# A fused attention, shared feed-forward and expert kernel on one core: routing logits of all groups ahead of the shared products, and the experts moved from behind batch 2 to behind batch 1

## Chip, cores and metric

One core of one Trainium2 chip. The metric is the device time of one execution in microseconds (us), lower is better. "PE" is TensorE, "DVE" VectorE, "ACT" ScalarE, "POOL" GpSimd and "SP" SyncE, which here issues the DMAs.

## What is computed

Input x is (4, 1024, 128). The reference, cut to what matters:

```python
xn = layernorm(x)
q, k = xn @ w_q, xn @ w_k                        # 64 wide
attn = softmax(causal(q @ k.T / 8)) @ (xn @ w_v1) @ w_v2
logits = xn @ w_router.T                         # 16 experts, top 1
score = sigmoid(logits) * onehot(argmax(logits))
expert = sum over e: (up_e * silu(gate_e)) @ down_e      # inputs score * xn, 256 wide
shared = (silu(xn @ w_gate.T) * (xn @ w_up.T)) @ w_down.T
out = x + attn + shared + expert
```

## The kernel before

Everything is written out by hand: each engine has its own list of calls, and semaphores order them across engines. An engine takes its list strictly in order, so a wait holds all that stands behind it. The 4096 tokens are 32 tiles of 128, in 8 groups of 4 tiles (`g`), two groups per batch (`b`, 4 batches).

**Stage one** handles the groups. For a group: layernorm statistics on DVE (`statistics`, L503, to `statistics_5`), the power -0.5 on POOL (`rsqrt`, L381), normalization into `rows` (DVE for groups 0 to 2, L537; POOL for 3 to 7, L429), transposition on PE (`transpose_x`, L1193), a copy and a rounded copy on ACT (`keep_xt`, L938 and L943), the low part on DVE (`xt_lo`, L544), logits and values in one product (`project_logits`, L1202, kept by ACT L948), q and k (`project_qk`, L1174 to L1176, kept by ACT L953), gate and up of the shared layer in two halves c (`gate_up`), the activation on ACT (`gate`, L958), the product on DVE (`hidden`, L551), and the down product (`down`, L1231), which DVE adds to `res` (`add_shared`, L557). All products in "high and low" form are three matmuls. In the loop of before, each turn takes the logits, q/k and the transposes of the next group around gate_up of the group before.

**Routing.** `choose` (four parts, the last is L588) makes a onehot per batch on DVE. After the last one `sum_tiles`, `count`, `place_experts`, `rank` and `place_tokens` give each token a slot in a list sorted by expert, padded to 128 (48 tiles, worked on in 24 pairs). POOL writes the 32 row tiles of `rows` to `scratch` in HBM by indirect DMA (L445), four in flight, and between them computes the low halves of 4 of the 16 experts' weights (`weights_lo`, L420); DVE does the other 12 (L662), ACT the high ones (`weights_hi`, L967). `scratch` has first been filled by SP from a blank row (L300).

**Attention.** Per batch 8 row tiles of scores (`scores`, L1339 to L1342), row maximum on DVE (L768), exponential on ACT (L1041), transposes in 12 steps (`transposes`, L1358; two PSUM tiles `mid` in turn), their copies on ACT (`keep_pt`, L1055), weighing with the values (`weigh`, L1375), the mixed tile kept (L1060 or L788), and the output product (`outputs`, L1399), added by DVE (L797). Before a batch, its q and k are loaded into both halves of a raw tile by four DMAs (`load_raw`, L288 and L289) and split into high and low parts. The calls of neighbouring batches are interleaved on PE.

**Experts.** SP reads the rows of a pair of slot tiles (`load_rows`, L317); PE transposes them (`transpose_rows`, L1317), ACT and DVE make the high and low part (L1047, L898), PE multiplies (L1174 to L1176), ACT and DVE apply silu, score and product (L1123, L876), PE transposes (L1497) and multiplies down (L1508), ACT keeps the result (L1133), and POOL scatters each of the 47 tiles to `y_rows` (L474). Between scatters POOL splits the keys of the next batch, first 304 columns, then 18 at a time (L453, L457). ACT loads another function table when it changes between exponential and silu (L990). The pairs come after batch 2's first half on PE; batch 3 follows them, with the rest of batch 2. At the end SP reads `y_rows` back, POOL and DVE add it (L486, L782), and SP stores.

## Time and profile before

| | us |
|---|---|
| three runs | 219.58, 214.93, 217.81 (median 217.81) |
| profiled execution | 216.53 |
| its span, first to last instruction | 214.7 |
| granted TensorE clock, mean | 0.996 of full |
| busy: PE 200.7, DVE 151.3, POOL 139.2, ACT 127.6 | of 214.7 |
| DMA moved | 28.38 MB |

The span is what the rows show; the execution has 1.8 us around it. A busy time says how long an engine had an instruction, not that it ran at its peak. What decides is in which places PE, the fullest, has nothing to do, and what it waits for there: a view in order of time gives a pause in brackets ahead of the row that ends it, with the engine that released it.

### The profile page before, as it was taken

The numbers are of one execution on the slowest core, as the hardware profiler recorded it, in microseconds if no ns is written. First come the engines' busy times: TensorE is split into PE (matmuls) and PEld (weight loads), VectorE is DVE, ScalarE is ACT, GpSimd is POOL, SyncE is SP. The second block draws the span as 40 slices with busy tenths as digits, with TensorE's granted clock in tenths as the row PEclk, the third lists the DMA queues.
The fourth block names the chain that finished last, engine by engine and source line by source line (L and its number), as shares of the span: only waits on it lengthen the run. The fifth ranks groups of instructions, "written<-read, shape, count | busy, mean of one in ns | idle before, by whom it ended". The sixth has DMA issues, their size and how long they took to land.

```text
span 214.7 us, 4543 instructions
## 1 busy us (share of the span) xinstructions
PE 200.7 (93%) x1289; PEld 161.8 (75%) x1289; DVE 151.3 (70%) x361; ACT 127.6 (59%) x302; POOL 139.2 (65%) x234
## 2 busy tenths in 40 slices
PE   4999999999999999999889999999999999978991
PEld 4787888888787666576556799999999999856661
DVE  2996969969789796889364767766766666734572
ACT  2375886776567876877457366544455445753750
POOL 3466693960088888787750069898898989985400
PEclk9999999999999999999999999999999999999998
DMA  5999999996018119216535413333322331000896
GB/s 154 300 369 344 237 272 188 146 181 290 3 50 221 50 37 216 71 37 154 144 64 54 56 46 88 87 81 82 97 69 83 84 84 36 22 0 0 264 339 186
DMA packets 33335, 28.38 MB, mean 132 GB/s; under 512 B 8835, under 2 KB 29450, under 8 KB 32672
## 3 DMA queue, kind: packets, MB, share of 16 engines
q1 hardware_dynamic: 30784, 23.85, 46.0%
q0 software_dynamic: 2528, 4.24, 6.4%
q8 instruction: 12, 0.20, 0.4%
q14 instruction: 11, 0.09, 0.1%
HBM read 14.36 MB, written 10.50 MB: 116 GB/s over the span
## 4 chain that ended last, share of the span: by engine, by line
PE 82%; DVE 5%; issue 3%; ACT 2%; POOL 2%; DMA 1%; another core or an unknown queue 1%; DVEq 0%; ACTq 0%
PE acc L1508 10%; PE mid L1358 8%; PE big L1174 8%; PE big L1176 8%; PE big L1175 7%; PE acc L1375 6%; PE acc L1231 6%; PE mid L1497 5%; PE big L1342 5%; PE big L1339 5%; PE acc L1399 3%; PE mid L1202 2%; PE mid L1317 2%; PE acc L1193 2%; POOL rows L429 2%
## 5 line engine op out<-in xcount | busy, mean ns | idle before, releaser
L474 POOL DMA_INDIRECT y_rows<-y,slot_info x47 | 47.4, 1009 | 22.6 <-ACT y L1133 14.6
L445 POOL DMA_INDIRECT scratch<-rows,slot x32 | 33.3, 1041 | 21.0 <-DVE slot L714 12.5
L768 DVE TENSOR_REDUCE negmax<-big 128x1 f32<-128x128 f32 (+7 forms) x32 | 23.9, 753 | 15.2 <-PE big L1342 6.3
L1055 ACT COPY pt<-mid 128x512 f32<-128x512 f32 (+3 forms) x48 | 21.9, 482 | 16.6 <-PE mid L1358 13.1
L869 DVE COPY eht<-mid 128x512 f32<-128x512 f32 (+1 forms) x24 | 16.3, 680 | 19.3 <-PE mid L1497 11.9
L1133 ACT COPY y<-acc 128x256 f32<-128x256 f32 (+1 forms) x24 | 8.8, 368 | 32.4 <-issue 16.6
L1041 ACT ACTIVATE prob<-big,negmax 128x128 f32<-128x128 f32 (+7 forms) x32 | 23.8, 746 | 4.3 <-DVE negmax L768 2.5
L1508 PEld LDWEIGHTS acc<-wed,eht 128*128 128x128 f32 x188 | 24.4, 191 | 1.8
L1508 PE MATMUL acc<-wed,eht 128*128 x188 | 24.8, 274 | 0.0
L1358 PE MATMUL mid<-identf,prob 128*128 128x128 f32 x144 | 22.5, 278 | 2.2 <-issue 1.9
L876 DVE SCALAR_TENSOR_TENSOR eh<-esg,slot_info,big 128x256 f32<-128x256 f32 x47 | 20.5, 477 | 3.2 <-ACT esg L1123 2.8
L1358 PEld LDWEIGHTS mid<-identf,prob 128*128 128x128 f32 x144 | 16.5, 141 | 7.8 <-issue 5.4
L1123 ACT ACTIVATE esg<-big,slot_info 128x256 f32<-128x256 f32 x47 | 19.9, 478 | 2.7 <-PE big L1176 2.1
L1174 PE MATMUL big<-weh,xeh 128*128 x47 | 20.5, 436 | 0.0
L1339 PE MATMUL big<-k_hi,q_hl 128*128 128x512 f32 (+3 forms) x48 | 18.5, 385 | 1.8 <-issue 1.8
L1375 PE MATMUL acc<-pt,vr_all 128*64 128x512 f32 (+3 forms) x80 | 17.9, 501 | 0.9 <-ACT pt L1055 0.9
L1342 PE MATMUL big<-k_lo,q_hl 128*128 128x512 f32 (+3 forms) x48 | 18.6, 393 | 0.0
L1176 PE MATMUL big<-weh,xel 128*128 x47 | 18.6, 395 | 0.0
L1175 PE MATMUL big<-wel,xeh 128*128 x47 | 18.4, 390 | 0.0
L429 POOL TENSOR_SCALAR rows<-res,ln,ln 128x128 f32<-128x128 f32 x20 | 17.9, 904 | 0.5
L381 POOL TENSOR_TENSOR ln<-ln,minus_half 128x4 f32<-128x4 f32 x8 | 8.4, 1057 | 10.8 <-DVE ln L530 10.8
L1231 PE MATMUL acc<-ws_raw,h 128*128 128x128 f32 x112 | 14.2, 277 | 0.1
(145 smaller groups left out, 459.1 us busy)
## 6 DMA issues: line engine op xcount, KB each, us to landing
we_raw<-w_gate_up SPq DMA_DIRECT2D x4, 1024.0 KB, 10.4
scratch<-blank SPq DMA_DIRECT2D x1, 3120.0 KB, 29.2
xe<-scratch SPq DMA_DIRECT2D x24, 130.0 KB
q_raw<-qk_all SPq DMA_DIRECT2D x8, 256.0 KB
k_raw<-qk_all SPq DMA_DIRECT2D x8, 256.0 KB
wed<-w_down SPq DMA_DIRECT2D x1, 2048.0 KB, 33.3
expert_out<-y_rows SPq DMA_DIRECT2D x8, 256.0 KB, 4.2
out<-res SPq DMA_DIRECT2D x7, 256.0 KB, 4.0
```

The lines of the kernel that those rows point to most:

```text
L445: pool.indirect_dma_start(scratch, bass.IndirectOffsetOnAxis(ap=slot[:, t:t + 1], axis=0), rows[:, t, :], None).then_inc(row_sent[t % FLY] ...
L474: pool.indirect_dma_start(y_rows, bass.IndirectOffsetOnAxis(ap=slot_info[:, t, 0:1].bitcast(U32), axis=0), y[p % NY][:, t % 2, :], None, b ...
L768: dve.tensor_reduce(negmax[:, i:i + 1], buf[:, at:at + (i + 1) * P], AX.X, ALU.max, negate=True).then_inc(max_ready, 1)
L1174: pe.matmul(dst, wh, mh, start=True, stop=False)
L1175: pe.matmul(dst, wh, ml, start=False, stop=False)
L1176: return pe.matmul(dst, wl, mh, start=False, stop=True)
L1231: last = pe.matmul(acc[u][:, cols], (h if g < NG - 1 else h_last)[c][:, cols], ws_raw[:, DOWN0 + c * P:DOWN0 + (c + 1) * P], start=c == 0, ...
L1339: pe.matmul(dst, q, k_hi[:, k0:k1], start=True, stop=False)
L1342: last = pe.matmul(dst, q, k_lo[:, k0:k1], start=False, stop=True)
L1358: last = pe.transpose(mid[n % 2][:, r * P:(r + 1) * P], prob[g * GT + r][:, kb * P:(kb + 1) * P], identf[:, :])
L1375: pe.matmul(acc[g][half:half + KD, c0:GC], flat(vr_all[:, b * BT + kb:b * BT + kb + 1, 0:KD]), pt[n % PTS][:, c0:GC], start=kb < 2, stop=T ...
L1508: last = pe.matmul(acc[0][:, v * P:(v + 1) * P], eht[q][:, v, c, :], flat(wed[:, bass.ds(e[v], 1), c * P:(c + 1) * P]), start=c == 0, stop ...
```

## The change

- Stage one on PE: transposes and logits of groups 3 to 7 are moved forward, so that all logits are out after the first half of gate_up(2). The transposed group is kept in `qk_all` (where q and k later overwrite it) instead of one shared tile, and `xt_hi` is a step of its own. DVE computes statistics of batches 2 and 3 and all choices early; ACT normalizes groups 4 and 6 (`shift`, `minus_mean` are new), POOL 3, 5 and 7. The score is computed once for all tiles.
- Counting, ranking and the slots come around gate_up(3), and the row transfers right behind; each is followed by a weight piece of 64 columns (32 pieces instead of 16 of 128).
- SP loads all of x first, then the weights of experts 12 to 15, then fills `scratch` (two rows per piece), then loads q and k of batch 0 and the other weights.
- The experts stand between batch 1 and batch 2. What interleaved batch 2 with batch 1 is gone; batches 2 and 3 are interleaved after the experts as batches 0 and 1 are. The keys that POOL splits are batch 2's; batch 3's are split by DVE, and its q and k are loaded after that. POOL adds four returned groups, DVE four.

On PE, ahead of the first expert product. Before (`prob` are exponentials, `pt` their transposed copies, `mixed` the mixed tile, `xe` the expert's rows):

```order
L1358 MATMUL mid<-identf,prob_128 128x128
L1358 MATMUL mid<-identf,prob_124 128x128
L1317 MATMUL big<-identf,xe_92 128x128 x2
L1375 MATMUL acc<-pt_132,vr_all 64x128
L1375 MATMUL acc<-pt_129,vr_all 64x512
L1375 MATMUL acc<-pt_130,vr_all 64x512
L1317 MATMUL mid<-identf,xe_95 128x128 x2
L1399 MATMUL acc<-wv_59,mixed_133 128x128 x4
L1358 MATMUL mid<-identf,prob_126 128x128
L1358 MATMUL mid<-identf,prob_127 128x128
L1358 MATMUL mid<-identf,prob_128 128x128
L1358 MATMUL mid<-identf,prob_124 128x128
L1302 TENSOR_LOAD step_experts
```

and now:

```order
L1395 MATMUL mid<-identf,prob_128 128x128
L1395 MATMUL mid<-identf,prob_124 128x128
L1354 MATMUL big<-identf,xe_93 128x128 x2
L1412 MATMUL acc<-pt_130,vr_all 64x384
L1395 MATMUL mid<-identf,prob_124 128x128
L1412 MATMUL acc<-pt_131,vr_all 64x256
L1412 MATMUL acc<-pt_132,vr_all 64x128
L1354 MATMUL mid<-identf,xe_96 128x128 x2
L1339 TENSOR_LOAD step_experts
L1204 REGISTER_ALU
L1204 ISA
L1204 MATMUL big<-weh,xeh_136 128x512
```

Batch 2's transposes (`prob_126` to `prob_124` with `mixed_133`) no longer stand between the two row transposes and the experts; in their place is the end of batch 1, down to its last weighing (64x128), which now stands right ahead of the second row transpose.

On POOL, at the first row transfers. Before (`wel` are the low weights):

```order
L381 TENSOR_TENSOR ln_80<-ln_79,minus_half 128x4
L429 TENSOR_SCALAR rows<-res,ln_74,ln_80 128x128 x4
L445 DMA scratch<-rows,slot 6144x130 x2
L420 TENSOR_TENSOR wel<-we_raw,weh 128x128
L445 DMA scratch<-rows,slot 6144x130 x2
L420 TENSOR_TENSOR wel<-we_raw,weh 128x128
```

and now:

```order
L394 TENSOR_TENSOR shift<-minus_mean,rstd 128x4
L443 TENSOR_SCALAR rows<-res,minus_mean,rstd 128x128 x4
L459 DMA scratch<-rows,slot 6144x130
L433 TENSOR_TENSOR wel<-we_raw,weh 128x64
L459 DMA scratch<-rows,slot 6144x130
L433 TENSOR_TENSOR wel<-we_raw,weh 128x64
L459 DMA scratch<-rows,slot 6144x130
```

One transfer, one piece of half the width, instead of two transfers and one piece.

On PE, at score tile 4 of the batch that follows the experts (`k_hi` and `k_lo` the keys, `eht` the last expert's hidden rows). Before:

```order
L1358 MATMUL mid<-identf,prob_127 128x128
L1358 MATMUL mid<-identf,prob_128 128x128
L1358 MATMUL mid<-identf,prob_124 128x128
L1339 MATMUL big<-k_hi,q_hl 128x512
L1342 MATMUL big<-k_lo,q_hl 128x512
L1339 MATMUL big<-k_hi,q_hl 128x128
L1341 MATMUL big<-causal,identb 128x128
L1342 MATMUL big<-k_lo,q_hl 128x128
L1358 MATMUL mid<-identf,prob_128 128x128
L1358 MATMUL mid<-identf,prob_124 128x128
L1508 REGISTER_ALU x2
L1508 ISA
```

and now:

```order
L1376 MATMUL big<-k_hi,q_hl 128x512
L1379 MATMUL big<-k_lo,q_hl 128x512
L1376 MATMUL big<-k_hi,q_hl 128x128
L1378 MATMUL big<-causal,identb 128x128
L1379 MATMUL big<-k_lo,q_hl 128x128
L1532 REGISTER_ALU x2
L1532 ISA
L1532 MATMUL acc<-wed,eht_145 128x128
L1532 ISA
L1532 MATMUL acc<-wed,eht_145 128x128
L1376 MATMUL big<-k_hi,q_hl 128x512
L1379 MATMUL big<-k_lo,q_hl 128x512
```

The transposes of batch 2 ahead of tile 4 and behind it are gone; the scores stand between expert downs alone.

The diff, cut to its core (calls in the order tables shown in part):

```diff
-            for b in range(B - 1):
-                if b < B - 2:
-                    load_x(b + 2)
-                load_weights(b)
+            load_x(2)
+            load_x(3)
+            load_weights(B - 1)
+            sp.wait_ge(blanked, 3)
+            sp.dma_start(scratch.rearrange("(t p v) r -> p t v r", p=P, v=2),
...
-            sp.wait_ge(blanked, 3)
-            sp.dma_start(scratch.rearrange("(t p) r -> p t r", p=P),
-                         blank[:, None, :].to_broadcast([P, NS, ROW])).then_inc(scratch_blank, 16)
+            for b in range(B - 1):
+                load_weights(b)
+            sp.wait_ge(scratch_blank, 16)
...
+            sp.wait_ge(q_lo_ready, 2 * (B - 2) + 2)
+            sp.wait_ge(k_lo_ready, FIRST + 2 * (B - 2) + 2)
+            load_raw((B - 1) * S)
...
+            def rsqrt(b):
+                t = slice(b % 2 * BT, (b % 2 + 1) * BT)
+                pool.wait_ge(var_ready, b + 2)
+                pool.tensor_tensor(rstd[:, t], var[:, :], minus_half[:, :], ALU.pow).then_inc(rstd_ready, 2)
+
+            def shifts(b):
+                t = slice(b % 2 * BT, b % 2 * BT + GT)
+                pool.wait_ge(rstd_ready, 2 * b + 2)
+                pool.tensor_tensor(shift[:, t], minus_mean[:, t], rstd[:, t], ALU.mult).then_inc(shift_ready, 1)
...
             for b in range(1, B):
-                for u in range(2):
-                    rsqrt(b, u)
-                    if b > 1 or u:
-                        normalize(2 * b + u)
+                rsqrt(b)
+                if b > 1:
+                    shifts(b)
+                normalize(2 * b + 1)
...
             for t in range(NT):
                 if t >= FLY:
                     pool.wait_ge(row_sent[t % FLY], 16 * (t // FLY))
                 pool.indirect_dma_start(scratch, bass.IndirectOffsetOnAxis(ap=slot[:, t:t + 1], axis=0),
                                         rows[:, t, :], None).then_inc(row_sent[t % FLY], 16)
-                if t % 2 and t // 2 < PIECES - BEHIND:
-                    weights_lo(t // 2)
-            for n in range(PIECES - BEHIND, PIECES):
-                weights_lo(n)
+                weights_lo(t)
...
             normalize(2)
-            to_score(0)
             top_logit(1)
+            batch_statistics(2)
+            hidden(0, 1)
+            xt_lo(2)
+            batch_statistics(3)
+            hidden(1, 0)
+            top_logit(2)
             dve.wait_ge(const_made, CONSTS)
-            choose(0, 0)
-            xt_lo(2)
-            choose(0, 1)
-            hidden(0, 1)
...
+            for part in range(4):
+                choose(0, part)
+            xt_lo(3)
+            add_shared(0)
+            top_logit(3)
+            for part in range(4):
+                choose(1, part)
...
-            hidden(NG - 3, 0)
             sum_tiles(0)
             sum_tiles(1)
-            hidden(NG - 3, 1)
+            hidden(2, 0)
             place_experts()
-            to_score(NG - 1)
-            add_shared(NG - 4)
+            to_score()
+            hidden(2, 1)
+            add_shared(1)
+            xt_lo(5)
             place_tokens()
-            hidden(NG - 2, 0)
+            hidden(3, 0)
+            add_shared(2)
+            weights_lo(0)
+            hidden(3, 1)
+            xt_lo(6)
...
+            row_max(2, 3, 4, 5, 6, 7)
+            split_k_hi(3, 0)
+            split_q_lo(3, 0)
+            split_k_lo(3, 0)
+            split_k_hi(3, 1)
+            row_max(3, 0)
+            split_k_lo(3, 1)
+            sums(2)
+            row_max(3, 1, 2)
+            split_q_lo(3, 1)
             row_max(3, 3, 4, 5)
+            add_attention(2, 0)
+            row_max(3, 6, 7)
             keep_mixed(2, 1)
-            row_max(3, 6, 7)
+            add_returned(DVE_ORDER[0])
             add_attention(2, 1)
...
+            keep_xt(5)
+            normalize(6)
+            keep_logits(5)
+            gate(1, 1)
+            keep_xt(6)
+            xt_hi(4)
+            keep_qk(3)
+            keep_logits(6)
+            keep_xt(7)
+            gate(2, 0)
+            keep_logits(7)
...
+            weights_hi(0)
+            weights_hi(1)
+            gate(3, 1)
+            keep_qk(5)
+            xt_hi(6)
+            split_q_hi(0, 0)
...
+            keep_pt(1, 6, 7, 8, 9, 10)
             rows_hi(0, 0)
             load_table(ACT.Silu)
+            keep_pt(1, 11)
             rows_hi(1, 1)
-            keep_pt(2, 7)
...
+            split_q_hi(3, 0)
+            keep_pt(2, 3)
+            exp(2, 7)
+            split_q_hi(3, 1)
+            keep_pt(2, 4, 5)
...
-            gate_up(1, 0, lambda: transpose_x(2))
-            for g in range(2, NG - 2):
-                project_logits(g)
-                project_qk(g)
-                if g > 2:
-                    gate_up(g - 1, 0)
-                transpose_x(g + 1)
-                down(g - 2)
-                gate_up(g - 1, 1)
+            transpose_x(2)
+            gate_up(1, 0)
+            project_logits(2)
+            transpose_x(3)
+            project_qk(2)
+            project_logits(3)
+            transpose_x(4)
+            down(0)
+            project_logits(4)
+            transpose_x(5)
+            gate_up(1, 1)
+            project_logits(5)
+            transpose_x(6)
+            project_qk(3)
+            project_logits(6)
+            transpose_x(7)
+            gate_up(2, 0)
+            project_logits(7)
+            down(1)
+            gate_up(2, 1)
...
+            project_qk(4)
+            count()
+            gate_up(3, 0)
+            rank()
+            down(2)
+            gate_up(3, 1)
+            for g in range(5, NG):
+                project_qk(g)
+                gate_up(g - 1, 0)
+                down(g - 2)
+                gate_up(g - 1, 1)
...
+            weigh(1, 2, 3)
+            transposes(1, 5, 6)
             outputs(1, 0)
+            transposes(1, 7)
+            weigh(1, 4, 5)
+            transposes(1, 8)
+            weigh(1, 6)
             transposes(1, 9)
-            scores(2, 4, 5)
-            weigh(1, 6, 7, 8, 9)
+            weigh(1, 7, 8)
             transposes(1, 10)
-            scores(2, 6)
+            transpose_rows(0, 0)
+            weigh(1, 9)
             transposes(1, 11)
-            transposes(2, 0)
-            scores(2, 7)
-            transposes(2, 1, 2)
             weigh(1, 10, 11)
-            weigh(2, 0, 1, 2)
...
-            transposes(2, 5, 6)
-            transpose_rows(0, 0)
-            weigh(2, 3, 4, 5)
             transpose_rows(1, 1)
-            outputs(2, 0)
-            transposes(2, 7)
...
             down(NP - 2, 0, e_before)
-            transposes(2, 9)
-            scores(3, 4)
-            transposes(2, 10)
+            scores(2, 4)
             _, e_before = ahead.pop()
             down(NP - 1, 1, e_before)
-            transposes(2, 11)
+            scores(2, 5)
+            transposes(2, 0)
+            scores(2, 6)
+            transposes(2, 1)
+            scores(2, 7)
+            transposes(2, 2, 3)
+            weigh(2, 0, 1, 2, 3)
+            transposes(2, 4, 5)
+            scores(3, 0, 1, 2)
+            transposes(2, 6)
+            scores(3, 3)
+            transposes(2, 7, 8)
+            weigh(2, 4, 5)
+            outputs(2, 0)
+            scores(3, 4)
...
-            transposes(3, 3)
-            weigh(3, 0, 1, 2, 3)
-            transposes(3, 4, 5)
+            transposes(3, 3, 4)
+            weigh(3, 2, 3)
+            transposes(3, 5)
             outputs(3, 0)
...
-LOW_PIECE = 128
-PIECES = 16
-BEHIND = 4
+LOW_PIECE = 64
+PIECES = 32
```

## Rows read from the trace of the kernel before

**Rows 1.** The page: span, busy time of TensorE, and its granted clock.
```profile
span 214.7 us, 4543 instructions
...
PE 200.7 (93%) x1289; PEld 161.8 (75%) x1289; DVE 151.3 (70%) x361; ACT 127.6 (59%) x302; POOL 139.2 (65%) x234
...
PEclk9999999999999999999999999999999999999998
```

**Rows 2.** PE timeline: its pauses (start us, us, engine line op, [pause <-releaser]).
```profile
19.88 0.50 PE L1174 MATMUL mid<-xth,wsh 128*128 128x512 f32 x1 [0.42 <-DVE xtl L544]
...
106.60 0.44 PE L1358 MATMUL mid<-identf,prob 128*128 128x128 f32 x2 [0.99 <-issue]
...
109.40 0.92 PE L1375 MATMUL acc<-pt,vr_all 128*64 128x384 f32 x4 [0.92 <-ACT pt L1055]
...
189.58 0.47 PE L1339 MATMUL big<-k_hi,q_hl 128*128 128x512 f32 x1 [1.40 <-issue]
...
197.42 0.44 PE L1358 MATMUL mid<-identf,prob 128*128 128x128 f32 x2 [0.87 <-issue]
```

**Rows 3.** PE timeline: starts of stretches that the change moves.
```profile
62.11 1.05 PE L1231 MATMUL acc<-ws_raw,h 128*128 128x128 f32 x8
...
65.62 0.39 PE L1339 MATMUL big<-k_hi,q_hl 128*128 128x512 f32 x1
...
76.00 0.30 PE L1339 MATMUL big<-k_hi,q_hl 128*128 128x128 f32 x1 [0.36 <-issue]
...
91.51 0.71 PE L1358 MATMUL mid<-identf,prob 128*128 128x128 f32 x5
...
116.22 0.48 PE L1174 MATMUL big<-weh,xeh 128*128 x1
...
203.16 1.04 PE L1358 MATMUL mid<-identf,prob 128*128 128x128 f32 x8
```

**Rows 4.** Groups of instructions by line (busy us, mean ns | idle before).
```profile
L588 DVE TENSOR_TENSOR onehot<-hot_sel,hot_first 128x128 bf16<-128x128 f32 x4 | 3.0, 748 | 0.1
...
L381 POOL TENSOR_TENSOR ln<-ln,minus_half 128x4 f32<-128x4 f32 x8 | 8.4, 1057 | 10.8 <-DVE ln L530 10.8
...
L429 POOL TENSOR_SCALAR rows<-res,ln,ln 128x128 f32<-128x128 f32 x20 | 17.9, 904 | 0.5
...
L457 POOL TENSOR_TENSOR k_lo<-k_raw,k_hi 128x18 fp32r<-128x18 f32 (+1 forms) x41 | 9.9, 241 | 0.1
```

**Rows 5.** POOL timeline: first, 25th and last row transfer, first scatter, last key piece.
```profile
58.74 1.57 POOL L445 DMA_INDIRECT scratch<-rows,slot  x1 [12.49 <-DVE slot L714]
...
98.74 0.96 POOL L445 DMA_INDIRECT scratch<-rows,slot  x1 [0.30 <-issue]
...
106.62 0.96 POOL L445 DMA_INDIRECT scratch<-rows,slot  x1 [0.30 <-issue]
...
124.82 1.01 POOL L474 DMA_INDIRECT y_rows<-y,slot_info  x1 [14.24 <-ACT y L1133]
...
189.24 0.24 POOL L457 TENSOR_TENSOR k_lo<-k_raw,k_hi 128x18 fp32r<-128x18 f32 x1
```

**Rows 6.** Tile view of wel, 0 to 214.7 us (ns min/median/max).
```profile
L420 POOL TENSOR_TENSOR wel<-we_raw,weh x16: 454/473/783, 61.6 to 108.8; 128x128 fp32r<-128x128 f32 x16
```

**Rows 7.** SP timeline: issues of the fill, a raw load, the first rows.
```profile
20.14 0.47 SPq L300 DMA_DIRECT2D scratch<-blank  x1
...
79.91 0.46 SPq L288 DMA_DIRECT2D q_raw<-qk_all  x1
...
109.10 0.90 SPq L317 DMA_DIRECT2D xe<-scratch  x2
```

**Rows 8.** ACT timeline: the table load before the experts.
```profile
114.37 1.28 ACT L990 ACT_TABLE_LOAD   x1
```

**Rows 9.** Windows of 27 to 48 and 88 to 92 us (busy us; PEclk, DMA share, GB/s).
```profile
27.00:48.00 21.00, 20.53 (x134) 17.95 (x133) 17.43 (x49) 15.50 (x32) 15.49 (x17) 1.00 1.23 190
...
88.00:92.00 4.00, 4.00 (x29) 2.61 (x27) 3.94 (x7) 3.03 (x7) 3.50 (x4) 1.00 0.11 35
```

460 lines of the change are left out of this document (204 added, 256 removed).

## Prediction

> **What bounds the kernel now.** I read the page first: TensorE (PE) is busy 200.7 of 214.7 us, at the full granted clock until the last slice [rows 1]. So the first question is not which engine is full but where PE stands still, and the PE timeline answers that: each row that starts after a pause names it in brackets. After the start-up only a handful of pauses exceed 0.4 us [rows 2]: 0.42 in the shared stage, 0.99 and 0.92 before the experts, 1.40 after them and 0.87 in the last batch. Everything else is matmuls back to back. The change neither adds nor removes PE work that costs anything (the same products, transposes and outputs in another order), so the result is a difference of pauses, and each piece of the new order must be priced by the stretch of the old trace that has the same pattern. The marks for that are the starts in [rows 3]: stage one ends at 62.11, batch 0's score tile 4 starts at 65.62, batch 1's scores at 76.00, batch 1's transposes 3 and 4 at 91.51, the first expert product at 116.22, batch 3's transposes 6 and 7 at 203.16, and the program ends 11.5 us after those.
>
> **Stage one (before: to 62.11).** The same eight groups. Transposes and logits of groups 3 to 7 move forward, between the pieces of groups 1 and 2; their inputs need VectorE (DVE) statistics of batches 2 and 3 early. I walked the new order by hand with durations of the same operations. DVE puts two whole statistics blocks (8 statistics at a spacing near 0.2 us plus seven small operations, 2.7 us each) ahead of the low parts of groups 2 and 3, and four choice blocks, each of some 1.65 us, whose last operation is the 0.75 us one [rows 4]. PE then waits about 0.2 us at group 1's q/k, 0.75 at group 2's, 0.4 each at the logits of group 6 and at down(5), 0.25 at gate_up(3): 2.0 us, which is what stage one lost before as well (the 0.42 of [rows 2] and several pieces below it). My walk ends at 61.6; I take -0.3 us. ScalarE (ACT) takes over the normalization of groups 4 and 6 from GpSimd (POOL), whose form costs 0.9 us a tile against four of ACT's in about 1.1; POOL's one rsqrt over 8 columns replaces two over 4 at 1.06 each: not seen in 8 columns, so between 1.06 and 2.1, hidden behind PE's gate_up(1,0) either way. Bounds for the stage: -1.5 (no pause left) to +4 (rivals below).
>
> **Rows.** The slots are ready at about 40.9 on this walk, so the first row transfer starts near 42.0 rather than 58.74 [rows 5]. Of before, 24 transfers and 12 half-expert pieces took from 58.74 to 98.74, 1.67 us a transfer. Now each transfer has a piece of 64 columns behind it in place of a 128 piece (0.47 us in the median, up to 0.78, [rows 6]) behind every second; half a piece each plus one more pause between kinds, less one between transfers, leaves about 1.68. The last ends at 42.0 + 31 x 1.68 + 1.0 = 95.1. SyncE (SP) issued the first read of the rows 1.5 us after the last transfer's end (106.62 + 0.96 against 109.10, [rows 5, 7]); with about 2.3 us to land the first rows are there at 98.9.
>
> **Up to the experts.** From 62.11 to 91.51 PE's order is that of before. Then batch 2's scores, transposes and weighings (which filled the waits for batch 1) are gone. What is left to the first expert product is 8.75 us of PE work: 22 transposes of batch 1 at 0.11 and those of 4 row tiles, ten weighings (0.5 us where 512 wide), one group of outputs. Two waits come on top. outputs(1,0) follows the transposes of steps 5 and 6 at once, while ACT must first copy step 5 and then the mixed tile: 0.85 us. And the last weighing needs step 11's copy, which stands on ACT behind the first rows' conversion and the table load of 1.28 us [rows 8] plus its use: 1.6 us. The removed waits of 0.99 and 0.92 [rows 2] thus have two successors of about the same size. In all 11.2 us, against 24.7 before: the experts start 13.5 us earlier. Rows are wanted at 99.6 and are there at 98.9. Bounds: 8.75 with no wait at all; above, every us by which the rows are late.
>
> **In the experts** PE works without a pause in either, about 66 us. POOL is the slower one there: 47 scatters with key pieces from 124.82 to the last key piece at 189.24 [rows 5]. PE's 1.40 wait at 189.58 [rows 2] is this: score tile 4 needs the second half of the low keys. The same pieces now belong to batch 2, the distance from experts' start to last piece (73.2 us) stays, and PE comes 0.8 us sooner since two groups of transposes no longer stand before it: it waits 2.2 in place of 1.4, and score tile 4 starts at the same distance.
>
> **After the experts.** Before, 13.6 us from 189.58 to 203.16. Now two batches stand there. From score tile 4 of batch 2 to the scores of batch 3 the pattern is batch 0's: 65.62 to 76.00 is 10.4, less two half downs of 0.9, plus the last expert's down of 0.45: 9.05. Here batch 3's raw q and k are loaded only once batch 2's low keys exist. Such a load was issued at 79.91 [rows 7] and the queues were nearly empty from 88 on [rows 9]: at most 8 us, I take 7. ACT's conversion then sits in front of the copy and of the last exponential that PE wants: +0.5. Then batch 1's pattern, 76.00 to 91.51, 15.5 us without a pause, and 3.0 for transposes 3 to 5, weighings 2 and 3, and outputs(3,0) with 0.2 of waiting. Sum 28.1, so +14.5 (bounds 13.8 to 16). Behind it the tail of 11.5 us is unchanged; the returned rows are added earlier, but DVE waited for PE there already.
>
> **Sum.** -0.3 - 13.5 + 14.5 = +0.7 us on the profiled execution of 216.53: 217.2. That execution is 1.3 us below the median of the three runs (217.81; 214.93 to 219.58), so the scatter of the runs is larger than the effect; I leave the figure unshifted and let the range's top carry it.
>
> **A rule on transfers.** The fill of the scratch rows goes from pieces of 520 bytes to 1040. In 27 to 48 us, when it moved, the queues carried 190 GB/s and were full [rows 9]. I assume that pieces twice as long need some 13 us in place of 20. The Trainium skill (DMA: Bandwidth & Descriptors, Specifications) has transfers at line rate from 512 bytes on, which would leave nothing to gain from 1040; the 190 GB/s at 520 bytes speaks against it.
>
> **Rivals.**
> 1. Faster, PE without holes: the waits that I set in front of outputs(1,0), the last weighing and score tile 4 don't appear (ACT gets ahead, POOL runs faster with fewer pieces beside it). 217.2 - 0.85 - 1.6 - 2.2 = 212.5. For it: full clock, and ACT has less to do around 90 than before. Against: two of the three are fixed by order within ACT's and POOL's own queues. 0.17.
> 2. Slower, rows late: if a 64 column piece costs as much as a 128 one (fixed cost), the period is 1.85, the last transfer ends 5.3 us later and the experts start 4.6 later: 221.8. It decides from the moment at which the last transfer ends after 95.8. Against: the key pieces of 18 columns, one of 304 among them, take 0.24 in the mean [rows 4]. 0.12.
> 3. Slower, weights late: the fill stands ahead of three of four weight loads on SP, where it was behind them (issued at 20.14, [rows 7]). If it needs its 20 us as before, experts 0 to 3 land near 45; ACT wants them at 39.7 and stands, gate(3,1) behind it, down(3) on PE 2.8 us late: 220.0. 0.10. It is also what the Trainium skill's 512 byte rule would give.
> 4. Slower, DVE as stage one's bound: POOL's 13 pieces beside DVE's loaded stretch from 42 to 60. If each holds a DVE operation by its own 0.35, DVE loses 4.5 and has 2 to spare: 219.7. The Trainium skill (SBUF — State Buffer, SBUF: two separate sides) has a GpSimd operation that reads SBUF and a DVE operation with two SBUF inputs block each other for a whole operation; the spread of [rows 6], 0.45 to 0.78 for one shape, agrees with it. Chance 0.06.
>
> **How the numbers follow.** Forecast 0.55, rivals as given. A measurement of this kernel tells some 2% (4.4 us) from no change. Over 2% faster takes most of rival 1 and a little of the forecast's scatter: 0.13. Over 2% slower: rival 2 and part of 3: 0.13. The range reaches from rival 1's edge, 213.0, to rival 2, 221.8.
>
> **What would show it.** First row transfer between 41 and 44; last one before 96; first expert product at 102 to 103.5 with a pause of 1 to 2 us just before on ACT's table load; score tile 4 of batch 2 after a pause near 2 us; batch 3's scores 9 to 10 us behind it; stage one's end within 1 us of 62. Wrong, if PE stands over 1 us anywhere in stage one, if the first transposes of rows wait for a load, or if the experts start before 100.

## The result, and the profile after

The changed kernel is slower: 222.75 us in the median of 10 runs (222.33 to 224.07) against 216.04 (214.72 to 220.87, 10 runs) before on the same chip, a ratio of 1.032 (95% interval 1.028 to 1.037). The forecast was 217.2, no difference, with 221.8 as the upper end. The profiled execution took 222.27 us with a span of 220.5.

The page, against [rows 1]: PE is busy 4.3 us longer for the same products, and two slices, from 176.4 and from 187.4 us, fall to 6 and 7 tenths; the clock row has a 7 in the slice from 181.9.

```profile
span 220.5 us, 4536 instructions
...
PE   4898999999889999989899999999999969799994
...
PEclk9999999999999999999999999999999997999999
```

The PE timeline has the pauses and marks that answer to [rows 2] and [rows 3] (start us, us, engine line op, [pause <-releaser]):

```profile
21.05 0.50 PE L1204 MATMUL mid<-xth,wsh 128*128 128x512 f32 x1 [0.93 <-DVE xtl L558]
...
58.37 2.02 PE L1258 MATMUL acc<-ws_raw,h 128*128 128x128 f32 x16 [0.94 <-DVE h L565]
...
63.76 0.50 PE L1204 MATMUL big<-xth,wsh 128*128 128x512 f32 x1 [0.63 <-DVE h L565]
...
65.26 1.05 PE L1258 MATMUL acc<-ws_raw,h 128*128 128x128 f32 x8
...
78.63 0.30 PE L1376 MATMUL big<-k_hi,q_hl 128*128 128x128 f32 x1
...
94.14 0.71 PE L1395 MATMUL mid<-identf,prob 128*128 128x128 f32 x5
...
97.18 1.35 PE L1436 MATMUL acc<-wv,mixed 64*128 64x128 f32 x8 [0.73 <-ACT mixed L1090]
...
105.83 0.43 PE L1412 MATMUL acc<-pt,vr_all 128*64 128x128 f32 x2 [0.56 <-ACT pt L1085]
...
106.92 0.49 PE L1204 MATMUL big<-weh,xeh 128*128 x1 [0.29 <-issue]
...
179.97 0.47 PE L1376 MATMUL big<-k_hi,q_hl 128*128 128x512 f32 x1 [1.90 <-issue]
...
189.11 1.12 PE L1412 MATMUL acc<-pt,vr_all 128*64 128x256 f32 x4 [0.78 <-ACT pt L1085]
...
191.75 0.30 PE L1376 MATMUL big<-k_hi,q_hl 128*128 128x128 f32 x1
...
210.47 1.04 PE L1395 MATMUL mid<-identf,prob 128*128 128x128 f32 x8
```

With these marks the forecast can be laid beside the trace, stretch by stretch:

| stretch (us) | before | forecast | after | error |
|---|---|---|---|---|
| start to stage one's end | 62.11 | 61.8 | 65.26 | +3.5 |
| to the first expert product | 54.11 | 40.6 | 41.66 | +1.1 |
| to score tile 4 behind the experts | 73.36 | 73.4 | 73.05 | -0.3 |
| to transposes(3,6,7) | 13.58 | 28.1 | 30.50 | +2.4 |
| to the end of the span | 11.54 | 11.5 | 10.04 | -1.5 |

Two stretches are over 2 us too long, stage one and the one behind the experts. The DVE timeline of stage one shows who holds PE in the first (columns as above):

```profile
15.89 1.17 DVE L551 TENSOR_SCALAR rows<-res,minus_mean,rstd 128x128 f32<-128x128 f32 x4 [0.82 <-POOL rstd L389]
...
21.69 1.65 DVE L514 BATCH_NORM_STATS2 stats<-res 128x6 f32<-128x128 f32 x8 [0.70 <-POOL rstd L389]
...
56.20 1.42 DVE L658 TENSOR_TENSOR wel<-we_raw,weh 128x512 fp32r<-128x512 f32 x2
57.55 0.67 DVE L565 TENSOR_TENSOR h<-sg,big 128x512 f32<-128x512 f32 x1
...
61.70 1.41 DVE L658 TENSOR_TENSOR wel<-we_raw,weh 128x512 fp32r<-128x512 f32 x2
63.03 0.67 DVE L565 TENSOR_TENSOR h<-sg,big 128x512 f32<-128x512 f32 x1
```

PE's pauses at 58.37 and 63.76 end as the hidden products at 57.55 and 63.03 are there, and each of these stood behind two weight pieces with DVE working without a gap. At the front DVE itself waited twice for POOL's power over 8 columns:

```profile
13.91 1.95 POOL L389 TENSOR_TENSOR rstd<-ln,minus_half 128x8 f32<-128x8 f32 x1 [1.21 <-DVE ln L543]
...
43.41 1.19 POOL L459 DMA_INDIRECT scratch<-rows,slot  x1 [14.24 <-DVE slot L710]
...
96.63 0.99 POOL L459 DMA_INDIRECT scratch<-rows,slot  x1 [0.17 <-issue]
```

Behind the experts there is something that no pause in brackets tells. The timeline of all engines around 187 us:

```profile
186.84 0.49 PE L1395 MATMUL mid<-identf,prob 128*128 128x128 f32 x3
...
188.65 1.23 DVE L776 TENSOR_REDUCE negmax<-big 128x1 f32<-128x1024 f32 x1 [2.29 <-remote]
...
188.69 0.37 ACT L1085 COPY pt<-mid 128x256 f32<-128x256 f32 x1 [1.20 <-PE mid L1395]
```

The score of tile 7 ended at 187.0 in PE's records and its transposes by 187.3, and DVE and ACT had nothing else to do. Yet both began within 0.04 us of each other at 188.7, 1.3 to 1.6 us late. I call this a late signal; in the whole trace the median distance from the end of a matmul to the start of what waits for it is 0.01 us. PE's records look as if it had gone on. That two engines get its signals late at the same moment is why I read this as PE standing; no row tells a PE that stood from one whose signals alone were held back. And before that, in 181 to 184.4 us, PE ran at the lower of its two levels of clock. Windows of 181 to 185 us (PE, PEld, DVE, ACT, POOL busy; PEclk, DMA share, GB/s):

```profile
181.00:183.00 2.00, 2.00 (x9) 1.59 (x9) 0.79 (x1) 1.05 (x3) 1.39 (x3) 0.50 0.83 189
183.00:185.00 2.00, 2.00 (x10) 1.69 (x10) 0.96 (x1) 0.86 (x2) 1.58 (x2) 0.66 1.02 273
```

Some executions, most of all of the kernel before, run some per cent longer at a lower mean clock and are left out of the ratios; in one group of runs (e1 to e4) five of its seven were such (223 to 231 us in all), so that no ratio is given for these four, and they are read by their traces.

### The profile page after: what moved, and what is told of

It is laid out like the page before. It is cut to its first block, busy times and chain, and to the rows that moved or that the text cites. A ratio compares the mean times of both kernels' runs of the same rounds, so it can differ in the third digit from the quotient of the medians.

```text
span 220.5 us, 4536 instructions
## 1 busy us (share of the span) xinstructions
PE 205.0 (93%) x1289; PEld 162.6 (74%) x1289; DVE 150.0 (68%) x352; ACT 130.3 (59%) x303; POOL 136.4 (62%) x243
## 4 chain that ended last, share of the span: by engine, by line
PE 71%; DVE 13%; issue 7%; ACT 3%; POOL 2%; DMA 1%; another core or an unknown queue 1%; DVEq 0%; ACTq 0%; POOLq 0%
PE acc L1532 9%; PE big L1204 7%; PE acc L1412 7%; PE big L1206 7%; PE big L1205 7%; PE mid L1395 7%; PE acc L1258 5%; PE mid L1521 5%; PE big L1379 4%; PE big L1376 4%; PE acc L1436 4%; PE mid L1354 2%; DVE stats L514 2%; DVE negmax L776 2%; PE mid L1230 2%
## 5 line engine op out<-in xcount | busy, mean ns | idle before, releaser
L459 POOL DMA_INDIRECT scratch<-rows,slot x32 | 34.2, 1068 | 19.3 <-DVE slot L710 14.2
L866 DVE COPY eht<-mid 128x512 f32<-128x512 f32 (+1 forms) x24 | 16.3, 679 | 19.2 <-PE mid L1521 11.8
L1395 PE MATMUL mid<-identf,prob 128*128 128x128 f32 x144 | 23.0, 283 | 0.7 <-ACT prob L1071 0.7
L1376 PE MATMUL big<-k_hi,q_hl 128*128 128x512 f32 (+3 forms) x48 | 19.2, 399 | 2.1 <-issue 1.9
L1412 PE MATMUL acc<-pt,vr_all 128*64 128x512 f32 (+3 forms) x80 | 19.8, 504 | 1.4 <-ACT pt L1085 1.3
L1379 PE MATMUL big<-k_lo,q_hl 128*128 128x512 f32 (+3 forms) x48 | 19.1, 404 | 0.0
L964 ACT ACTIVATE sg<-big 128x512 f32<-128x512 f32 x16 | 9.6, 598 | 13.7 <-PE big L1206 11.9
L433 POOL TENSOR_TENSOR wel<-we_raw,weh 128x64 fp32r<-128x64 f32 x32 | 14.4, 451 | 0.9
```

The costliest lines, as they stand in the source:

```text
L459: pool.indirect_dma_start(scratch, bass.IndirectOffsetOnAxis(ap=slot[:, t:t + 1], axis=0), rows[:, t, :], None).then_inc(row_sent[t % FLY] ...
L1376: pe.matmul(dst, q, k_hi[:, k0:k1], start=True, stop=False)
L1379: last = pe.matmul(dst, q, k_lo[:, k0:k1], start=False, stop=True)
L1395: last = pe.transpose(mid[n % 2][:, r * P:(r + 1) * P], prob[g * GT + r][:, kb * P:(kb + 1) * P], identf[:, :])
L1412: pe.matmul(acc[g][half:half + KD, c0:GC], flat(vr_all[:, b * BT + kb:b * BT + kb + 1, 0:KD]), pt[n % PTS][:, c0:GC], start=kb < 2, stop=T ...
```

## Experiments

Marks of the traces that the sections below use (us; "tile 4" and "scores" are those of the batch behind the experts and of the one after it; the last column is by how much the most belated signal of PE behind 125 us came late, from the recorded end of a matmul to the start of the DVE or ACT instruction that waits for it, where over 0.4):

| run | stage one's end | batch 1's scores | experts | tile 4 | next scores | span | ratio (95%) | longest delay of a signal |
|---|---|---|---|---|---|---|---|---|
| before | 62.11 | 76.00 | 116.22 | | 183.43 | 214.7 | | 1.7 |
| after | 65.26 | 78.63 | 106.92 | 179.97 | 191.75 | 220.5 | 1.032 | 1.6 |
| e1 | 63.43 | 78.40 | 106.69 | 183.79 | 198.44 | 227.2 | | 1.7 |
| e2 | 64.85 | 78.21 | 106.50 | 183.50 | 197.54 | 226.3 | | 2.0 |
| e3 | 65.32 | 78.68 | 106.39 | 182.63 | 198.52 | 227.3 | | 2.1 |
| e4 | 65.34 | 78.69 | 116.22 | | 188.31 | 217.0 | | 2.4 |
| e5 | 61.82 | 75.72 | 115.10 | | 182.31 | 214.1 | 0.997 (0.993 to 1.001) | 1.7 |
| e6 | 65.36 | 78.74 | 107.19 | 180.11 | 192.29 | 222.1 | 1.029 (1.021 to 1.038) | 2.8 |
| e7 | 65.41 | 78.77 | 107.20 | 181.90 | 198.02 | 228.4 | 1.042 (1.033 to 1.051) | 5.9 |
| e8 | 62.57 | 77.54 | 105.25 | 178.06 | 195.08 | 225.5 | 1.040 (1.029 to 1.051) | 6.5 |
| e9 | 65.37 | 78.74 | 107.20 | 180.73 | 191.11 | 219.9 | 1.023 (1.020 to 1.025) | none |
| e10 | 61.89 | 75.77 | 119.04 | | 186.25 | 222.0 | 1.024 (1.008 to 1.039) | none |
| e11 | 65.07 | 78.45 | 106.90 | 186.41 | 199.04 | 227.8 | 1.053 (1.036 to 1.070) | 4.2 |
| e12 | 62.72 | 77.68 | 105.38 | 176.86 | 186.05 | 214.8 | 1.005 (1.002 to 1.007) | none |
| e13 | 62.95 | 77.90 | 105.61 | 185.58 | 194.76 | 223.5 | 1.030 (1.022 to 1.039) | 2.2 |
| e14 | 62.94 | 77.92 | 105.57 | 181.70 | 190.93 | 219.7 | 1.009 (1.002 to 1.016) | 1.6 |
| e15 | 65.44 | 78.81 | 116.86 | | 187.49 | 217.8 | 1.000 (0.993 to 1.007) | 2.7 |
| e16 | 62.88 | 77.91 | 105.68 | 181.90 | 191.08 | 219.8 | 1.010 (1.004 to 1.016) | 1.9 |
| e17 | 62.93 | 77.91 | 115.43 | | 182.65 | 213.6 | 0.995 (0.992 to 0.997) | 2.8 |
| e18 | 65.30 | 78.65 | 106.94 | 178.49 | 187.72 | 216.5 | 1.007 (1.004 to 1.010) | none |

A ratio is weak where few executions of the kernel before stand under it: five for e9 to e12, and two (218.27 and 219.52 us) for e13 to e16, on a chip on which it took 215 to 218 us in the group of e17 and e18.

### e1 to e3: three waits, each taken away by itself

e1, DVE (the same for the other two places; the last two pieces then follow hidden(7,1)):

```diff
-            weights_lo(3)
-            weights_lo(4)
             hidden(5, 1)
+            split_q_lo(0, 0)
+            weights_lo(3)
+            weights_lo(4)
```

> The changed kernel, with hidden(4,1), hidden(5,1) and hidden(6,1) put ahead of DVE's two weight pieces each (the pieces follow later, the last ones behind hidden(7,1)). Theory A, DVE's order: the pauses of PE at 58.37 (0.94) and 63.76 (0.63) are the price of two pieces of 0.7 us standing in front of hidden; they go, stage one ends at 63.3 to 63.9 instead of 65.26 and the total is 1.3 to 2 us below the changed kernel (ratio to before near 1.024 instead of 1.032). Rival, DVE is full: the pieces only push what comes next, the first row maxima and exponentials of batch 0 are late by the same amount, and score tile 0 to the scores of batch 1 grows from 13.4 to over 14.5 us with the total unchanged.

Both were half right. The two pauses went and stage one ended 1.9 us earlier (63.43 against 65.3), as theory A says; batch 1's scores came only 0.2 to 0.3 earlier, as the rival says: score tiles 4 and 5 now stood behind exponentials whose maxima waited for the pieces (pauses of 0.60 each). A wait that is taken from one place of a full engine comes back behind it until there is a place with slack.

e2, POOL:

```diff
-                pool.tensor_tensor(rstd[:, t], var[:, :], minus_half[:, :], ALU.pow).then_inc(rstd_ready, 2)
+                for u in range(2):
+                    h = slice(u * GT, (u + 1) * GT)
+                    pool.tensor_tensor(rstd[:, t][:, h], var[:, h], minus_half[:, h], ALU.pow).then_inc(rstd_ready, 1)
```

> The changed kernel with POOL's power over 8 columns written again as two over 4, each releasing its half. Theory B: the 8 column power (1.95 us) holds DVE's normalize(2) for 0.8 and with it the statistics behind it; in halves the first is there after 1.06, normalize(2) starts 0.8 us earlier, PE's wait at 21.05 (0.93) falls to near 0.2 and the first row transfer comes 0.5 to 0.9 us earlier; stage one's end gains 0.5 to 0.9. Theory A (order in DVE later on) and full DVE: the gain is used up by the waits at hidden(5,1) and hidden(6,1), stage one's end moves by under 0.3.

The pause at 21.05 fell from 0.93 to 0.47 and the first row transfer came 0.4 us earlier (43.00). Unlike e1's, this gain of 0.4 to 0.5 was kept all the way to the experts (106.50). The expected 0.5 to 0.9 was a little high.

e3, ACT:

```diff
-            rows_hi(0, 0)
-            load_table(ACT.Silu)
             keep_pt(1, 11)
+            rows_hi(0, 0)
+            load_table(ACT.Silu)
```

> The changed kernel with ACT's last copy of batch 1 (step 11) put ahead of the first rows' conversion and the table load. Theory C: the pause at the last weighing (0.56 at 105.83, some 0.9 in all) goes and the experts start 0.5 to 0.9 us nearer to stage one's end (41.66 us behind it now). Rival: the copy was needed by nothing sooner than the conversion, rows' transposition and conversion are what the first expert product waits for, and the distance stays within 0.2 us.

As theory C: the distance from stage one's end to the experts fell from 41.66 to 41.07.

### e4 and e15: the new stage one with the experts in their old place

> The changed kernel's stage one, rows, weights and POOL pieces, but with the experts back behind the first half of batch 2 and all that follows in the order of before. If stage one alone carries the loss: 216.0 + 3.2 = 219.2, ratio to before 1.014 to 1.017, stage one's end at 65.3, and the new placement costs the other 3.5 us (a part of it ahead of the experts, more behind them). If the placement costs nothing and stage one everything: ratio 1.03. If the placement costs it all, with stage one's delay absorbed by the pauses of 0.99, 0.92 and 1.40 of before: ratio near 1.00.

> The kernel of e4: the changed stage one with the experts in their old place. Here the 7 last scatters are bare as in before. If stage one's 3.2 us are absorbed by the waits ahead of the experts (in e4 the first expert product stood at 116.22, where it is in before), the ratio is 1.00 to 1.01 and the new place carries nearly all of the loss of 3%; if they are not, 1.013 to 1.02.

Stage one ended 3.3 us late (65.44), and the kernel took about as long as before (ratio 1.000, 0.993 to 1.007, over two executions of before; e17 rests on more). So the loss that I saw first is not what the time is made of: with the experts where they were, much of stage one's delay disappears. The first expert product stood at 116.22 and 116.86 against 116.22. In before the stretch ahead of it holds the pauses of [rows 2] at 106.60 and 109.40, and late signals of 2.1 and 1.8 us at 107.4 and 108.9; with the transfers over by 97 us neither e4 nor e15 has one there. Not every execution of before has them either: in e5 the same transfers stand bare, no signal is late there, and the first expert product comes at 115.10. Against that trace, 1.1 to 1.8 us of the delay are left at the experts. The new place is what costs nearly all of the 3%.

### e5 to e8: keys earlier, and four edits together

e7 is `K_FIRST, K_PIECE = 304, 20` in place of `304, 18`; e8 is e1, e2, e3 and e7 together.

> The kernel before, unchanged, profiled on the chip of this group of runs. In the earlier group it took 223 to 231 us, at a granted clock of 0.961 to 0.992, where it took 214.7 to 220.9 on the first chip. Theory D: TensorE stops now and then for 0.5 to 3 us with work in its queue (its signals reach DVE and ACT that much after the recorded end of the matmul), this happens more on some chips, and after such a stop the granted clock is at its lower level for 3.4 us. Then the trace shows more late signals than the 9.5 us of the first trace, and the lower clock right behind the longest. Rival: the lower clock comes on its own and the stops are the same on each chip.

> The changed kernel, unchanged, on the same chip as the others of this group. If its loss is in its order, stage one's end is at 65.3, the experts start near 106.9 and the rest shows the same stretches as the first trace of it, with the ratio to before between 1.02 and 1.04. If the loss depends on how much TensorE stops on a chip, the first two hold and the stretches in and behind the experts do not: on the earlier group's chip three variants of it took 76 to 77 us from the first expert product to score tile 4 instead of 73.05 and stood near 1.00 of before.

> The changed kernel with POOL's key pieces of 20 columns instead of 18, 36 pieces in place of 40. The last piece comes 4 scatters, some 6 us, earlier. Theory E: score tile 4 of batch 2 waits for the low keys alone, the pause of 1.90 at 179.97 goes, TensorE's granted clock then does not fall to its lower level in the 3.4 us behind it (181.0 to 184.4, some 1.7 us lost), and the kernel gains 2.5 to 3.5 us over the changed one. Rival: only the pause goes (1.5 us) and the clock falls later; or the tile waits for the exponentials anyway, and nothing changes.

> The changed kernel with all four edits: hidden ahead of the weight pieces, the power in halves, the last copy of batch 1 ahead of the table load, key pieces of 20 columns. If the parts add up as measured one by one (0.2, 0.4, 0.6 at the experts' start, 2.5 to 3.5 behind them) it is 3.7 to 4.7 us below the changed kernel and 1 to 1.5% above before; if POOL's scatters set the pace behind the start of the experts, what is won ahead of them comes back as a wait there and the gain is that of the keys alone.

e5 did not show more late signals on another chip: there were fewer than in the first trace (4.6 us in sum against 9.5). e6 repeated the result. e7 and e8 were the surprise. Taking waits away left both some 1% slower than the changed kernel (1.042 and 1.040 against 1.029 in the same group; 224.5 to 226.2 and 223.9 to 227.2 us against 222.5 to 223.8), and PE's signals came up to 6.5 us late. In e7's timeline (its profiled execution took 230.1 us, longer than its other three; e8's, with the same stops, is of its usual time):

```profile
177.71 0.41 PE L1521 MATMUL mid<-identf,eh 128*128 128x128 f32 x2
177.85 0.98 POOL L485 DMA_INDIRECT y_rows<-y,slot_info  x1 [0.30 <-issue]
179.14 0.98 POOL L485 DMA_INDIRECT y_rows<-y,slot_info  x1 [0.30 <-issue]
...
184.09 0.42 DVE L866 COPY eht<-mid 128x256 f32<-128x256 f32 x1 [3.73 <-remote]
184.18 0.37 ACT L1148 COPY y<-acc 128x256 f32<-128x256 f32 x1 [2.67 <-remote]
```

DVE's copy waits for the transposes of 177.71. What differs from the changed kernel is that POOL's scatters follow each other bare, that is with no other work between them, one per 1.29 us, from 174 on in place of 180. Where I had seen late signals before, it was the same: at 107 to 109 in the kernel before, where the last eight row transfers stand bare, at 194 to 198 there behind the last key piece, and at 188.7 in the changed one.

### e9 to e14: the scatters spaced, or laid bare

Spacer (e9, e10, and e12 and e14 on top of e8; e10 also has `BEHIND = 0` in place of 4, which puts a weight piece behind every second row transfer to the last):

```diff
+                    if k_column(t) >= S:
+                        for n in range(2):
+                            if pads[0]:
+                                pool.wait_ge(spaced, pads[0])
+                            pads[0] += 1
+                            pool.tensor_tensor(both[:, :], sq[:, :], m2[:, :], ALU.add).then_inc(spaced, 1)
```

> The changed kernel, with two small GpSimd additions (0.2 us each) behind each of the 7 last scatters, which have no key piece behind them. Theory F: TensorE's signals come late (1.3 to 2.8 us late at 188.7 in the first two traces of the changed kernel, up to 6 us with key pieces of 20, where 11 scatters stand bare) in the stretches in which GpSimd issues indirect DMAs with nothing between them, one per 1.3 us. With a spacer the period is 1.55 to 1.7, no signal behind score tile 4 is over 0.5 us late, the clock stays at its higher level, and the stretch from score tile 4 of batch 2 to batch 3's scores falls from 11.8 to 12.2 us to 9.5 to 10; total 1.5 to 3 us below the changed kernel. Rival G: the stops come from TensorE's own stream at the end of the experts, and a spacer changes nothing.

> The changed kernel with key pieces of 36 columns: 20 pieces, behind the first 20 scatters; the other 27 scatters stand bare. Theory F: TensorE's signals are late from about 140 us on, not only behind 176, and the experts take several us more (ratio to before 1.05 or more), with lower clock in several places, though POOL has less to do. Rival G: the keys are ready long before they are wanted, the pause of 1.9 goes, and the kernel is 1 to 2 us below the changed one.

> The changed kernel with the four edits of e8 and spacers behind the 11 scatters without a piece. Theory F: what e8 lost behind the experts (its experts started 1.7 to 1.9 us earlier than in the changed kernel, and it still ended 3 us later) comes back, and the kernel is 4 to 6 us below the changed one: ratio to before 1.00 to 1.015. Rival G: as e8, ratio near 1.04.

In their marks all three went as theory F says. e9 has no late signal behind 125 us, and batch 3's scores stand 10.38 us behind tile 4 in place of 11.78 (12.18 in e6); in time it gained little, a ratio of 1.023 against 1.032 and 1.029 on other chips. The pause ahead of tile 4 was still there, and longer (2.34), because the first spacer stands ahead of the last key piece, and so was the lower clock behind it (180.7 to 184.1). e11, with less work for POOL and 27 bare scatters, had the highest ratio of all. Its timeline shows the stop in the middle of the experts:

```profile
152.38 0.38 PE L1354 MATMUL mid<-identf,xe 128*128 128x128 f32 x2
...
154.75 0.98 POOL L485 DMA_INDIRECT y_rows<-y,slot_info  x1 [0.30 <-issue]
156.03 0.98 POOL L485 DMA_INDIRECT y_rows<-y,slot_info  x1 [0.30 <-issue]
156.77 0.69 DVE L866 COPY eht<-mid 128x512 f32<-128x512 f32 x1 [5.20 <-remote]
156.81 0.37 ACT L1077 CAST xeh<-mid 128x256 fp32r<-128x256 f32 x1 [1.78 <-remote]
```

ACT's conversion waited for transposes that PE recorded 4 us earlier, and the clock stood at its lower level from 157.2 to 164.0. e12 is e8 with spacers: 216.81 us against 225.83, though on another chip, so both ran once more on one.

> The kernel of e8 (four edits, 11 bare scatters at the end) on the same chip as e14. Theory F: signals of TensorE 2 to 6 us late between 174 and 184, lower clock behind them, ratio to before 1.03 to 1.045, and 6 to 9 us above e14. If the chip made the difference: within 2 us of e14.

> The kernel of e12 (the same with spacers behind the 11 scatters) on the same chip as e13. Theory F: no late signal behind 130 us, no lower clock before the last slice, 216 to 217.5 us, ratio to before 1.00 to 1.01. If the chip made the difference: 222 or more here, as e13.

225.34 against 220.88 us: the spacers alone are worth 4.5 us, less than the 6 to 9 expected but not the chip's doing. e13's stops were shorter than e8's, 2.2 us at most. Windows of 174 to 192 us, e13 first, then e14:

```profile
174.00:192.00 18.00, 15.72 (x93) 12.17 (x93) 9.64 (x18) 11.03 (x30) 9.17 (x10) 0.91 0.26 61
```

```profile
174.00:192.00 18.00, 17.34 (x115) 13.27 (x114) 13.26 (x24) 14.79 (x37) 13.44 (x26) 1.00 0.26 63
```

PE does 22 matmuls more in the same time, at full clock. What spoke against my expectation is that e14 too had late signals, some 18 of 0.4 to 1.6 us from 120 to 169 us, in the experts' loop, where each scatter has a piece or a spacer behind it. The loop took 76.1 us there against 71.5 in e12, of the same kernel. e1 to e4, e13, e15 and e16 have such signals as well; e17 and e18, on the same chip as e13, have none behind 131 us in the loop. They go by the group of runs: all eight traces of the groups e1 to e4 and e13 to e16 have them, whatever the kernel, and the traces of the other groups have, away from bare scatters, one place of up to 0.8 us at most, so that marks in and behind the loop compare within a group only. So bare indirect DMAs are one way into such a stop, and neither the only one nor a certain one (e5's row transfers).

> The kernel before, with the same spacers behind its 7 last scatters and with the four held back weight pieces between the last row transfers, so that no more than two indirect DMAs follow each other bare. Theory F: the late signals at 107 to 109 and at 194 to 198 (sum 9.5 us in one trace, 4.6 in another) go, and the kernel gains 1 to 2.5 us (ratio 0.988 to 0.995). Rival G: ratio 1.00.

A miss in time, slower, with a ratio of 1.024 (1.008 to 1.039), though the late signals all but went. One of 0.8 us was left at 110.1; behind 125 us none was, and the old 13.58 us from score tile 4 to transposes(3,6,7) fell to 11.8. But the price came elsewhere. Timeline rows of PE, SP and DVE:

```profile
114.12 0.69 PE L1326 MATMUL big<-identf,xe 128*128 128x128 f32 x2 [4.11 <-DMA xe<-scratch]
```

```profile
205.19 4.57 SPq L347 DMA_DIRECT2D expert_out<-y_rows  x8
...
209.25 1.25 DVE L791 TENSOR_TENSOR res<-res,expert_out 128x512 f32<-128x512 f32 x1 [7.27 <-DMA expert_out<-y_rows]
```

The pieces between the last transfers made the rows late (the first expert product stood at 119.04, and PE's clock was at its lower level from 113.8 to 117.2), and the later last scatter made the returned rows late, and DVE had most of its six groups still to add when PE had ended. In the old place both are nearly critical; in the new one no pause of PE ended with rows.

### e16 to e18: adding up

e16 spreads DVE's remaining weight pieces behind the row maxima one at a time and weighs step 4 ahead of outputs(1,0).

> e12 with two more edits: DVE's seven remaining weight pieces are spread behind batch 0's and batch 1's row maxima one at a time, and the weighing of step 4 stands ahead of the outputs of batch 1's first half. In e12 score tiles 4 and 5 waited 0.86 and 0.71 for exponentials behind two pieces each, and the outputs 0.89 for the mixed tile. These fall to 0.2, 0.2 and 0.4: the experts start at 103.2 to 104 instead of 105.4, and the total is 1 to 2 us below e12: 215 to 216, ratio to before 0.995 to 1.00. If POOL's scatters set the pace from there on, the start gains and score tile 4 of batch 2 waits by as much: within 0.4 us of e12.

No gain: the experts started at 105.68 against 105.57 in e14. The wait for the mixed tile went (0.73 in e14), but tile 5 of batch 0 waited 1.00 us in place of 0.60, with a signal 1.4 us late at 67.4. Expectation missed.

> The kernel of e4 and e15 (changed stage one, experts in their old place) with hidden ahead of the weight pieces and the power in halves. Stage one's end moves from 65.4 to 62.9 and batch 1's scores from 78.8 to 77.8, as in e14. If TensorE's own chain of work sets the experts' start there (in e15 the rows were there long before), it comes 0.8 to 1 us earlier than 116.2 to 116.9 and the ratio is 0.995 to 0.997. If other waits absorb it, as they did stage one's 3.2 us in e15, ratio 1.00 within 0.002.

215.33 us, ratio 0.995 (0.992 to 0.997), over 11 executions and 18 of before: a small gain, far under 2%, but the fastest of all, below both kernels. It keeps the early logits and leaves the experts where they were.

> The changed kernel with key pieces of 20 columns and spacers behind the 11 bare scatters, stage one and the stretch to the experts as in the changed kernel. The experts start at 106.9 to 107.2, score tile 4 of batch 2 stands 71.5 us behind on a chip without stops in the experts (73.05 in the changed kernel), batch 3's scores 9.2 us behind that, no lower clock before the last slice: 218.5 to 219, ratio to before 1.012 to 1.016, halfway between e9 (1.0225) and e12 (1.0045). If the early edits were worth nothing, as e12.

Marks as expected, the time a little better: 1.007. With stage one untouched, key pieces and spacers take back 2.5 of the 3.2% (on another chip; e6 had 2.9%). The marks split it: score tile 4 1.5 us earlier (the wait for the keys, 178.49 against 179.97), batch 3's scores 2.55 nearer to it (9.23 against 11.78: the late signal, and the clock that no longer falls).

## Why the prediction was wrong

**The forecast as a whole.** The span came out 5.1 us over the forecast: +3.5 in stage one, +1.1 up to the experts and +2.4 behind them, less 0.3 and 1.5 elsewhere. Right were the large terms: the experts came forward by 9.3 us (I said 13.5), their stretch kept its length to 0.3 us, the same work stood behind them. Two steps failed, "Stage one", whose -0.3 was +3.15 (below), and "After the experts", the sum of 28.1, and in it the 9.05 + 0.5 from score tile 4 to batch 3's scores. The trace has 11.78, e12 and e18 have 9.2. I took batch 0's pattern, which runs at full clock with a weight piece behind every second of POOL's transfers, and put it where POOL issues its last seven scatters bare. The rows to see it were there: [rows 2] has three pauses whose releaser is only "issue", one ahead of the experts and two behind them, and [rows 5] has transfers with [0.30 <-issue] and nothing between. I priced these pauses by their length and took them for plain waits; the one at 189.58 is indeed one for the keys, the other two stand at late signals.

**Score tile 4.** "It waits 2.2 in place of 1.4": 1.90 was shown, the distance 73.05 against 73.4. Right, but taken as harmless. Behind the pause PE's clock fell to the lower level for 3.4 us in after and e9; in e6, with a pause of 1.75, it stayed up there and fell at 191.1, behind a late signal of 2.8 us; in e12, e14 and e18, which have neither there, it stayed up. So such a fall came behind a pause or a stop each time, and the pause alone did not always bring it. From e9 (10.38) and e18 (9.23) the lower clock costs about 1.2 us; the rest of 11.78, some 1.4, I put down to the late signal. Both are differences across chips.

**Stage one.** "-0.3 us" was +3.15, still inside its bound of +4. This was the largest error by the marks, though no pause of PE passed 1 us, my sign for it. Two things were mis-sized: the power over 8 columns (1.95, 1.64 and 1.64 us, inside my bounds of 1.06 to 2.1, but not hidden: 0.82 and 0.70 of DVE's time waited for it), and two hidden products each behind two weight pieces, which I had at 0.4 for down(5) and at nothing for gate_up(7,1) against 0.94 and 0.63. Taken away together they gave back 2.6 us of the 3.15 (e12). What this is worth in the new place is read from e12 against e18, which differ in these edits and e3's alone: 1.0 us at batch 1's scores, 1.6 at the experts and 1.7 in the span, on two chips. The rest came back as waits for exponentials behind DVE's weight pieces, as in e1. In the old place half of the delay or more was taken up ahead of the experts (e4, e15).

**Up to the experts.** 41.66 against 40.6: the two waits were there (0.73 and 0.56 in brackets, I had said 0.85 and 1.6), and the first expert product waited 0.29 more. The rest is work that I priced too low: without the pauses the rows from 94.14 to 106.92 hold 11.2 us in place of 8.75, among them 27 transposes in 3.9 us where I had 22 at 0.11.

**Rows.** First transfer 43.41 (42.0), period 1.72 (1.68), last one's end 97.6 (95.1). Past the 95.8 that I had set as the point from which rival 2 decides, and yet no wait for rows, because PE was late by more. The rival's price of a 64 column piece was wrong too: 0.33 us where undisturbed.

**The tail.** "11.5 unchanged" became 10.0. Before, DVE and the queues were busy to the end; now POOL adds four groups and the stores are out of the way. The last window, of after, where [rows 3] ends with 11.5 us:

```profile
210.50:220.50 10.00, 7.08 (x56) 4.75 (x54) 2.30 (x9) 3.33 (x8) 0.00 (x0) 1.00 0.38 108
```

**The rivals.** Rival 1 named the right pauses: with two of the three gone or smaller, e12 reached 214.8 in span, but its claim that they would not appear was false. Rival 3 was wrong: the fill landed 17.0 us after its issue where it had taken 29.2, the queues carried 336 GB/s in the slice from 16.5 us where [rows 9] has 190, and no weights were late. The Trainium skill (DMA: Bandwidth & Descriptors, Specifications) has line rate from 512 bytes on, which as I read it would leave no such gain; but other traffic beside the fill changed as well, so that this is no clean test of the pieces' length. DMA issues of after, and its page (40 slices of 5.5 us):

```profile
scratch<-blank SPq DMA_DIRECT2D x1, 3120.0 KB, 17.0
```

```profile
GB/s 152 284 345 336 291 328 429 251 36 36 56 207 40 48 36 188 84 43 50 55 51 83 83 79 92 81 89 74 84 78 62 30 37 158 148 311 112 0 147 49
```

Rival 4 named the right engine for the wrong reason. DVE did bound stage one, but by the order of its own list: beside POOL's pieces its products `hidden`, which read one input from PSUM, took no longer. Groups of 42 to 65 us, of before, then of after:

```profile
L551 DVE TENSOR_TENSOR h<-sg,big 128x512 f32<-128x512 f32 x6 | 4.3, 723 | 0.7 <-ACT sg L958 0.6
```

```profile
L565 DVE TENSOR_TENSOR h<-sg,big 128x512 f32<-128x512 f32 x8 | 5.5, 682 | 3.2 <-PE acc L1258 1.6 <-issue 1.6
```

Operations with two inputs in SBUF are another matter. POOL and DVE timeline of after:

```profile
67.35 0.68 DVE L658 TENSOR_TENSOR wel<-we_raw,weh 128x512 fp32r<-128x512 f32 x1
67.49 0.72 POOL L433 TENSOR_TENSOR wel<-we_raw,weh 128x64 fp32r<-128x64 f32 x1
...
194.31 1.27 POOL L497 TENSOR_TENSOR res<-res,expert_out 128x512 f32<-128x512 f32 x1 [1.16 <-DMA expert_out<-y_rows]
194.59 1.53 DVE L665 SCALAR_TENSOR_TENSOR q_hl<-q_raw,q_hl 64x512 fp32r<-64x512 f32 x1
```

POOL's piece, 0.33 us where undisturbed, began within DVE's operation and ended 0.18 us behind it; so do the pieces at 61.99 and 71.17. DVE's split, 0.69 us in the median, began within POOL's addition and ended 0.54 behind it. Whichever started second was held to the end of the other, as the Trainium skill (SBUF — State Buffer, SBUF: two separate sides) has it, and this trace agrees. The mechanism of rival 4 is there, then, and its price was wrong: in 42 to 65 us DVE's operations were held by 0.13 us at most, some 0.7 in sum in place of 4.5, because a piece is short and mostly POOL came second.

**Range and chances.** No rival had the case that came: every stretch priced by its twin at full clock. A range whose top was set by single named delays, none of which met another, was too narrow: stage one was inside its own bound (+3.15 against +4), the stretch behind the experts 0.9 us outside its own (+16.9 against +16), and I did not let the two come together.
